# Front rewritten as contiguous pieces: L built by two engines, F·R read from PSUM, first half of the bias products behind the first transposes of L

### What does this kernel compute?

```python
h = maximum(layernorm(x), 0); x0 = h                  # (16, 512, 128)
h = h @ fc_in_w.T + fc_in_b
for _ in range(8):
    f = sigmoid(alpha)[:, None] * 0.5 * (adj @ h - h) + h @ (w * clip(d, 0, 1) @ w.T) - h + x0
    h = h + f / 8
out = x + h
```

### Which lines change?

`adj` comes as separate contiguous arrays: block column 0 in its own DMA, block row 0 in a second, then each further shell (column first); `matrices` is issued behind shell 1, and x per batch. Of L, VectorE makes the diagonal block and most of the column, ScalarE the last block of the column and the row. The powers of R up to 4 are copied by VectorE (before ScalarE), their low part is VectorE's (before GpSimd's), and the high powers are formed ahead of L's first transposes, with short dummy matmuls between (`FILL_R`). F·R goes to two PSUM banks and VectorE adds it to C from there (`FR` in SBUF is gone). The bias products are now a matrix of b times R_hi and R_lo, three matmuls for each half, and the binomial factor is applied by ScalarE as it leaves PSUM; the first half stands behind the first four transposes, and GpSimd's `Rb` and `Rb_lo` are gone. The row sums of L come with the rounding of L_hi. `lt_low(3)` on VectorE stands ahead of the normalizing and of the C terms, which are ordered anew.

```diff
+    return [[(r, s) for r in range(s, t_count)] + [(s, c) for c in range(s + 1, t_count)] for s in range(t_count)]
...
-        FR = sb("FR", [P, STEPS + 1, P])
...
-        Rb = sb("Rb", [P, 2, GIANT, P])
-        Rb_hi, Rb_lo = pair("Rb", [P, 2, GIANT, P])
-        ones_square = sb("ones_square", [P, P], F32R)
-        G = sb("G", [P, 2, GIANT * P])
+        ones_square = sb("ones_square", [P, P])
+        b_square_hi, b_square_lo = pair("b_square", [P, P])
+        G = sb("G", [P, 2, GIANT, P])
...
+        ps_fr = [ps_tp[0], ps_tp[1]]
+        ps_x0T = [ps_st[0], ps_st[1]]
...
+        ps_g = [ps_tp[0], ps_st[1]]
...
-            for s in range(T):
+            sp.dma_start(adj_sb[:, 0:T, :], adj_column0).then_inc(shell_in[0], 16)
+            sp.dma_start(adj_sb[:, T:2 * T - 1, :], adj_row0).then_inc(row_in, 16)
+            for s in range(1, T):
                 lo, hi = shell_start[s], shell_start[s] + len(shells[s])
-                sp.dma_start(adj_sb[:, lo:hi, :], adj_blocks[:, lo:hi, :]).then_inc(shell_in[s], 16)
+                sp.dma_start(adj_sb[:, lo:hi, :], adj_shells[s]).then_inc(shell_in[s], 16)
+                if s == 1:
+                    sp.dma_start(mats[:], matrices).then_inc(mats_in, 16)
             for b in range(NB):
-                sp.dma_start(xs[:, b], x_rows[:, b]).then_inc(x_in[b], 16)
-            sp.dma_start(mats[:], matrices).then_inc(mats_in, 16)
+                sp.dma_start(xs[:, b], x_rows[b]).then_inc(x_in[b], 16)
...
         def _(pool):
-            def r_low(n):
-                pool.wait_ge(R_hi_set, n + 1)
-                four = slice(1 + 4 * n, 5 + 4 * n)
-                nc.gpsimd.tensor_tensor(R_lo[:, four, :], R[:, four, :], R_hi[:, four, :].bitcast(F32),
-                                        ALU.subtract).then_inc(R_lo_set, 1)
             for k in range(T):
                 pool.wait_ge(L_hi_set, k + 1)
                 nc.gpsimd.tensor_tensor(L_lo[:, k], L[:, k], L_hi[:, k].bitcast(F32), ALU.subtract).then_inc(L_lo_set, 1)
-                if k == 1:
-                    pool.wait_ge(F_hi_set, 1)
-                    nc.gpsimd.tensor_tensor(F_lo[:], fc_sb, F_hi[:].bitcast(F32), ALU.subtract).then_inc(F_lo_set, 1)
-                    r_low(0)
-            r_low(1)
...
         def _(act):
+            def l_column(s):
+                if s == 0:
+                    act.wait_ge(gate_set, 1)
+                act.wait_ge(shell_in[s], 16)
+                nc.scalar.activation(L[:, T - 1, s, :], adj_sb[:, shell_start[s] + T - 1 - s, :], ACT.Copy,
+                                     scale=gate[:, T - 1:T]).then_inc(L_col_set, 1)
+            def l_row(s):
+                at = shell_start[s] + T - s
+                if s == 0:
+                    act.wait_ge(row_in, 16)
+                nc.scalar.activation(L[:, s, s + 1:T, :], adj_sb[:, at:at + T - 1 - s, :], ACT.Copy,
+                                     scale=gate[:, s:s + 1]).then_inc(L_row_set, 1)
+            def l_high(k):
+                act.wait_ge(L_dve_set, k + 1)
+                if k < T - 1:
+                    act.wait_ge(L_row_set, k + 1)
+                elif k:
+                    act.wait_ge(L_col_set, k)
+                nc.scalar.activation(L_hi[:, k], L[:, k], ACT.Copy, accum_out=u_col[:, k:k + 1]).then_inc(L_hi_set, 1)
...
+            def g_whole(n):
+                act.wait_ge(G_done, n + 1)
+                for j in range(1 + 4 * n, 5 + 4 * n):
+                    ins = nc.scalar.activation(G[:, j % 2, (j - 1) // 2, :], ps_g[n][:, (j - 1 - 4 * n) * P:(j - 4 * n) * P],
+                                               ACT.Copy, scale=float(comb(STEPS, j)))
+                ins.then_inc(G_set, 1)
+            r_high(0)
+            l_column(0)
+            l_row(0)
+            l_high(0)
+            lt_high(0)
+            l_column(1)
+            l_row(1)
+            l_high(1)
+            lt_high(1)
+            act.wait_ge(R_done, 4)
+            nc.scalar.activation(R[:, 5:9, :], ps_tp[1][:], ACT.Copy).then_inc(R_set, 1)
+            l_column(2)
+            l_row(2)
+            l_high(2)
+            r_high(1)
+            lt_high(2)
+            l_high(3)
+            g_whole(0)
...
             l2_high(3)
+            g_whole(1)
             z_high(0)
...
         def _(pe):
             def transpose_l(k):
-                pe.wait_ge(L_T_set, k + 1)
-                pe.wait_ge(L_act_set, 1)
+                pe.wait_ge(L_dve_set, k + 1)
+                if k < T - 1:
+                    pe.wait_ge(L_col_set, k + 1)
+                if k:
+                    pe.wait_ge(L_row_set, k)
...
-                if b:
-                    pe.wait_ge(LT_lo_set, 3)
+                pe.wait_ge(LT_lo_set, 3 + b)
...
-                pe.wait_ge(FR_set, 2)
+                pe.wait_ge(FR_used, b + 1)
...
+            def make_g(n):
+                if n:
+                    pe.wait_ge(x0T_set, NB)
+                pe.wait_ge(b_lo_set, 1)
+                pe.wait_ge(R_lo_set, n + 1)
+                four = slice(1 + 4 * n, 5 + 4 * n)
+                product(ps_g[n][:], (b_square_hi[:], b_square_lo[:]), (R_hi[:, four, :], R_lo[:, four, :]), True,
+                        True).then_inc(G_done, 1)
...
+            warm_up(FILL_R[0])
+            powers_of_r(1, 1, 1, 1)
+            warm_up(FILL_R[1])
+            powers_of_r(2, 2, 1, 2)
+            warm_up(FILL_R[2])
             pe.wait_ge(ident_set, 1)
-            warm_up(WARM_R)
-            powers_of_r(1, 1, 1, 1)
-            warm_up(WARM_R2)
+            high_powers_of_r()
             transpose_l(0)
-            powers_of_r(2, 2, 1, 2)
+            make_g(0)
             transpose_l(1)
-            l2_part(0)
+            l2_high_part(0)
+            l2_low_parts(0)
             transpose_l(2)
-            l2_part(1)
-            high_powers_of_r()
+            l2_high_part(1)
+            l2_low_parts(1)
             transpose_l(3)
-            l2_part(2)
+            l2_high_part(2)
+            l2_low_parts(2)
             fr(0)
+            fr(1)
...
         def _(dve):
-                for n, r in enumerate(range(s + 1, T if s else T - 2)):
-                    ins = nc.vector.tensor_scalar(L[:, r, s, :], adj_sb[:, at + T - s + n, :], gate[:, r:r + 1], None, ALU.mult)
-                ins.then_inc(L_T_set, 1)
-                if s < T - 1:
-                    ins = nc.vector.tensor_scalar(L[:, s, s + 1:T, :], adj_sb[:, at + 1:at + T - s, :], gate[:, s:s + 1], None,
-                                                  ALU.mult)
-                    ins.then_inc(L_set, 1)
+                for n, r in enumerate(range(s + 1, T - 1)):
+                    ins = nc.vector.tensor_scalar(L[:, r, s, :], adj_sb[:, at + 1 + n, :], gate[:, r:r + 1], None, ALU.mult)
+                ins.then_inc(L_dve_set, 1)
...
+            def add_fr(n):
+                dve.wait_ge(FR_done, n + 1)
+                add_c([(STEPS - j, ps_fr[n][:, (j - 1 - 4 * n) * P:(j - 4 * n) * P], float(comb(STEPS, j)))
+                       for j in range(1 + 4 * n, 5 + 4 * n)])
+                dve.wait_ge(C_chain, added[0])
+                nc.vector.memset(unused[:, n:n + 1], 0.0).then_inc(FR_used, 1)
...
+            powers_of_r(1, 1, 1)
+            dve.wait_ge(ones_square_set, 1)
+            nc.vector.tensor_scalar(b_square_hi[:], ones_square[:], b_col, None, ALU.mult).then_inc(b_hi_set, 1)
+            powers_of_r(2, 2, 2)
+            dve.wait_ge(b_hi_set, 1)
+            nc.vector.scalar_tensor_tensor(b_square_lo[:], ones_square[:], b_col, b_square_hi[:].bitcast(F32), ALU.mult,
+                                           ALU.subtract).then_inc(b_lo_set, 1)
+            dve.wait_ge(dt_ident_set, 1)
+            dve.wait_ge(R_set, 2)
+            add_c(in_turn(r_terms(0, 2), r_terms(1, 1), r_terms(2, 1)))
+            powers_of_r(3, 3, 4)
+            r_low(0)
...
             make_l(3)
             lt_low(1)
             statistics(0)
             statistics(1).then_inc(ln_chain, 1)
+            r_low(1)
+            lt_low(2)
...
+            lt_low(3)
             normalize(0)
-            r_terms = [c_terms(k)[:-1] for k in range(STEPS)]
-            f_term = [c_terms(k)[-1:] for k in range(STEPS)]
-            dve.wait_ge(dt_ident_set, 1)
-            dve.wait_ge(R_set, 4)
-            add_c(in_turn(r_terms[4], r_terms[6], r_terms[2]))
-            lt_low(3)
             normalize(1)
-            dve.wait_ge(FR_set, 1)
-            add_c(f_term[4] + f_term[6])
+            add_fr(0)
+            add_fr(1)
             x0T_low(0)
...
+            add_c(in_turn(r_terms(6, 7), r_terms(4, 7), r_terms(2, 2)[1:]))
             l2_low(0)
```

More of the change, by code:

```diff
@@ L40, with build @@
 WARM_UP = 20
-WARM_R, WARM_R2 = 6, 2
+FILL_R = (4, 4, 8)
 def shell_blocks(t_count):
-    return [[(s, c) for c in range(s, t_count)] + [(r, s) for r in range(s + 1, t_count)] for s in range(t_count)]
-def build(nc, x_rows, adj_blocks, columns, matrices, fc_b, out):
-    NB, T, D = x_rows.shape[1:]
```

(105 more changed lines are left out.)

18 lines of the change are left out of this document (1 added, 17 removed).

### What does the profiler show before the change?

How to read it: one execution, slowest core, us unless ns; L and a number is a source line. 1 busy time by engine, 2 the same in 40 slices (tenths; PEclk the granted TensorE clock), 3 DMA queues, 4 the chain that set the end, 5 groups by cost and what they waited for, 6 DMA issues and landing times.

```text
span 75.8 us, 1132 instructions; the slowest of 8 cores (73.9 to 75.8 us)
## 1 busy us (share of the span) xinstructions
PE 66.5 (88%) x399; PEld 58.6 (77%) x399; DVE 54.6 (72%) x144; ACT 30.4 (40%) x65; POOL 20.3 (27%) x36
## 2 busy tenths in 40 slices
PE   4890499999995499999999999999999999999930
PEld 4780487788883388988899978888799999999920
DVE  1310869999899998889999999867973780690440
ACT  6210779731746158989972300201211440440000
POOL 5270067690079700390007000330330000000000
PEclk9999999999999999999999999999999999999999
DMA  0959810000000000000000000000000000000051
GB/s 8 177 118 296 313 58 0 0 0 0 0 4 0 0 9 0 0 0 4 0 0 0 0 9 0 0 0 0 0 0 0 0 0 9 0 0 0 32 176 69
DMA packets 1877, 2.43 MB, mean 32 GB/s; under 512 B 208, under 2 KB 1360, under 8 KB 1872
## 3 DMA queue, kind: packets, MB, share of 16 engines
q1 hardware_dynamic: 1872, 2.36, 11.7%
HBM read 1.84 MB, written 0.52 MB: 31 GB/s over the span
## 4 chain that ended last, share of the span: by engine, by line
PE 76%; DMA 9%; DVE 7%; issue 2%; ACT 2%; SPq 1%; DVEq 0%
PE ps_acc L352 12%; PE ps_acc L354 11%; PE ps_acc L353 11%; DMA adj_sb<-adj_blocks 9%; PE ps_tp L352 6%; PE ps_tp L354 6%; PE ps_tp L353 6%; DVE C L635 5%; PE ps_acc L397 3%; PE ps_acc L400 3%; PE ps_st L389 3%; PE ps_st L354 3%; PE ps_st L352 3%; PE ps_st L353 3%; PE ps_acc L403 2%; PE ps_tp L434 2%
## 5 line engine op out<-in xcount | busy, mean ns | idle before, releaser
L296 ACT ACTIVATE S_hi<-S 128x256 fp32r<-128x256 f32 x12 | 5.0, 418 | 19.7 <-DVE S L610 19.7
L354 PE MATMUL ps_acc<-S_hi,L2T_lo 128*128 128x256 f32 x32 | 9.1, 284 | 0.0
L352 PE MATMUL ps_acc<-S_hi,L2T_hi 128*128 128x256 f32 x32 | 9.1, 284 | 0.0
L353 PE MATMUL ps_acc<-S_lo,L2T_hi 128*128 128x256 f32 x32 | 9.0, 282 | 0.0
L635 DVE SCALAR_TENSOR_TENSOR C<-R,C 128x128 f32<-128x128 f32 x21 | 7.7, 413 | 0.1
L208 POOL TENSOR_TENSOR L_lo<-L,L_hi 128x512 fp32r<-128x512 f32 x4 | 5.3, 1326 | 9.0 <-ACT L_hi L257 9.0
L531 DVE TENSOR_TENSOR S_lo<-S,S_hi 128x256 fp32r<-128x256 f32 (+1 forms) x14 | 7.2, 523 | 0.3 <-ACT S_hi L296 0.3
L233 POOL TENSOR_TENSOR xq<-q,xs 128x256 f32<-128x256 f32 x4 | 2.9, 736 | 12.2 <-DVE q L600 12.2
L353 PEld LDWEIGHTS ps_acc<-S_lo,L2T_hi 128*128 128x128 f32 x32 | 6.1, 190 | 0.0
L352 PEld LDWEIGHTS ps_acc<-S_hi,L2T_hi 128*128 128x128 f32 x32 | 6.1, 189 | 0.0
L354 PEld LDWEIGHTS ps_acc<-S_hi,L2T_lo 128*128 128x128 f32 x32 | 6.0, 188 | 0.0
(11 more groups left out here) (158 smaller groups left out, 187.9 us busy)
## 6 DMA issues: line engine op xcount, KB each, us to landing
xs<-x_rows SPq DMA_DIRECT2D x2, 256.0 KB, 6.9
out<-y SPq DMA_DIRECT2D x4, 128.0 KB, 2.1
adj_sb<-adj_blocks SPq DMA_DIRECT2D x1, 448.0 KB, 6.6
adj_sb<-adj_blocks SPq DMA_DIRECT2D x1, 320.0 KB, 6.9
adj_sb<-adj_blocks SPq DMA_DIRECT2D x1, 192.0 KB, 7.0
mats<-matrices SPq DMA_DIRECT2D x1, 128.0 KB, 6.9
cols<-columns SPq DMA_DIRECT2D x1, 67.0 KB, 2.2
adj_sb<-adj_blocks SPq DMA_DIRECT2D x1, 64.0 KB, 6.7
```

The costliest lines, as they stand in the source:

```text
L296: nc.scalar.activation(S_hi[(s + 1) % 2][:, t], S[:, t], ACT.Copy).then_inc(S_hi_set, 1)
L352: nc.tensor.matmul(o, a[0], b[0], start=start, stop=False)
L353: nc.tensor.matmul(o, a[0], b[1], start=False, stop=False)
L354: return nc.tensor.matmul(o, a[1], b[0], start=False, stop=stop)
```

### How long did it take before?

| what | value |
|---|---|
| time, median of 2 runs | 78.33 us (78.05 to 78.61) |
| the profiled execution: its time | 77.59 us |
| its span (slowest core; all cores) | 75.8 us (73.9 to 75.8) |
| TensorE matmul (PE) busy | 66.5 us, 88% of the span |
| VectorE (DVE) busy | 54.6 us, 72% |
| ScalarE (ACT) busy | 30.4 us, 40% |
| GpSimd (POOL) busy | 20.3 us, 27% |
| granted TensorE clock, slowest core | 0.999 |

### Did it help?

The edit saved 3.7% of the run time.

The changed kernel takes 75.27 us (median of 11 runs, 75.00 to 75.72), the kernel before 78.22 us in the same comparison: ratio 0.9633, 95% interval 0.9602 to 0.9664, faster by 2.9 us. The profiled execution took 75.00 us with a span of 73.2 us on its slowest core; the other cores span 71.7 to 72.7 us, where seven of the eight cores before lay within 0.3 us of each other.

What follows compares the result with a forecast made beforehand. The prediction took TensorE to bound the kernel from 25.7 us on, so gains came from the front or its work: -2.0 -1.8 -1.6 +0.8 +0.5 +0.7 = -3.4 us, giving 74.9 us, between 73.3 and 76.9.

Steps and rivals of the forecast that it cites:

- The wait of 2.0 us for the low part goes, so the time does: Front: TensorE's 2.01 us wait for L's last transposed low part, behind six C terms, nearly all goes: minus 2.0 us.
- Dummies and powers of R bring the higher clock level early: minus 1.8: Front: filling TensorE's 2.80 us idle gap should bring 2.4 GHz earlier for matmul groups and transposes: minus 1.8 us.
- The bound of 2.4 us: Most the earlier higher clock level could save over two groups of four 512-column matmuls and eight transposes: 2.4 us.
- The powers move ahead of L, minus 1.6, and L starts 0.8 later: Front: powers (1.06 us) and high powers (0.75 us) precede L, minus 1.6; L's transposes await R's low part, plus 0.8.
- Six bias matmuls for four, plus 0.5: Bias products on TensorE: they take six matmuls where four stood, costing plus 0.5 us.
- The first product of Z waits for L2's low part, plus 0.7: Before Z: VectorE adds eight F·R terms before x0's low parts, so Z's first product waits for L2's low part: plus 0.7 us.

### Why was the prediction right in its time, and where its steps were not?

The forecast was 74.9 us, from 73.3 to 76.9 us; 75.27 us were measured. The direction and the size are right. Most of the steps that carried the sum were not, and the time came out because errors cancelled: that part is luck.

**The main cause.** VectorE is freed from GpSimd and takes the last low part of L's transpose early. In the kernel before, with both (GpSimd's Rb work left out, one low part of R moved from GpSimd to VectorE, the new order) 1.7 us of the 2.9 us are there: ratio 0.9779 (0.9759 to 0.9799). The order alone gave nothing (1.0037), leaving out GpSimd's Rb work alone 0.4 us (0.9952), and three GpSimd operations whose results nothing reads, put back into the changed kernel, cost 2.2 us. Two chains meet at the first product of Z: TensorE's through L2, held by the low part, and VectorE's through C terms, normalizing and x0's low parts, held by GpSimd. The run with both is not the change itself (its bias products leave out the binomial factors and b), so 1.7 us is a size and not an exact share. Moving R's low part to VectorE was not run alone, so what that part would give without the new order is not shown. The slowest core hides some of the effect: on the median core the Rb work alone was worth 1.0 us and both together 2.2 us, while the order alone still gave nothing.

**"The wait of 2.0 us for the low part goes, so the time does."** The step that failed. The wait went, but its length was not its worth. With only the order changed TensorE waited 1.08, 0.39 and 0.71 us a little later instead, and the time was 78.53 us. The prediction saw six C terms take 4.33 us and read them as work. It also took TensorE as the limit from 25.7 us on, busy for all of the 12.00 us from 26 to 38 us; after the change TensorE is busy for 10.82 us of this stretch and VectorE for 11.30. The same six C terms took 1.53 us when GpSimd was quiet: 2.8 us were GpSimd's, and the sum has no term for it. The row of GpSimd beside that of VectorE would have shown it. In the kernel before the six C terms ran from 20.74 to 25.07 us, and GpSimd worked from 21.29 us to past their end:

```profile
21.29 1.29 POOL L208 TENSOR_TENSOR L_lo<-L,L_hi 128x512 fp32r<-128x512 f32 x1 [4.39 <-ACT L_hi L257]
22.55 1.32 POOL L202 TENSOR_TENSOR R_lo<-R,R_hi 128x512 fp32r<-128x512 f32 x1
23.83 2.14 POOL L221 TENSOR_TENSOR Rb<-R,b_binom 128x512 f32<-128x512 f32 x2
```

The Trainium skill (SBUF — State Buffer, section on the two separate sides) says that VectorE and GpSimd share one pair of SBUF ports as an exclusive lock: a GpSimd operation contends with a VectorE operation in a two-port mode, and, if it reads SBUF, with one that has two SBUF inputs; the one that starts first holds the pair for its whole length and the other blocks. The traces agree: 1.23 us of normalizing became 3.86 us, and a 0.17 us operation took 1.15 us and ended with GpSimd's.

**"Dummies and powers of R bring the higher clock level early: minus 1.8."** On most cores they did; on the core that sets the time they did not. One core of the changed kernel went from its first high power to F·R in 12.03 us, the slowest in 13.24 us, and their spans are 71.7 and 73.2 us. On the slowest core L2's first product fell from 4.32 to 2.83 us and the two groups of transposes by 0.4 us, but the high powers took 1.41 us in place of 0.69 us, and the first half of the bias products 1.42 us, where the second half, at the higher level, took 0.69 us. By these rows the term was about 0.5 us on the slowest core and 1.7 us on the other, an estimate. Of it the dummies alone are worth 0.4 us in the time: without them all cores were like the slowest, and the kernel took 75.64 us, a difference that is not clear of noise. With 16 dummies instead of 8 behind the third and fourth power, in TensorE's idle stretch ahead of R's low part, the time fell to 74.40 us, so most of the missing part was there to be had. The metric is the slowest of eight cores, so a gain that most cores have counts for little. The bound of 2.4 us is also low: two groups of 0.88 us and eight transposes, of which four took 1.09 us at the lower level and 0.60 us at the higher, make 2.7 us.

The Trainium skill (TensorE: Matmul & The Clock Gate, section on what is actually happening) says that the number of slow matmuls at the start differs from run to run of the same kernel; here it differs from core to core in one execution.

**"The powers move ahead of L, minus 1.6, and L starts 0.8 later."** The two terms named for the move, 1.06 and 0.75 us, add to 1.8 us; in TensorE's sequence the powers and high powers held 0.86 and 0.69 us, so 1.6 us is the better figure. They moved, but as the longer road on the slowest core: L's transposes started 1.76 us later there (10.35 us against 8.59 us), 0.7 us of which is the lower level at the high powers. The median core started them only 0.3 us later (9.34 us against 9.06 us), so 0.8 us was too little for the one and too much for the other. On the slowest core the first product of L2 started 1.9 us later (12.95 against 11.04 us): half of the bias products now stands between the transposes, 1.42 us where the powers took 0.86 us. The delay is made up by 22 us, where F·R starts at 22.18 us against 22.42 us. Adj was no longer the limit: its first column landed 4.1 us after its issue at 1.15 us, and the idle time ahead of the high powers ended with R's low part.

**"Six bias matmuls for four, plus 0.5."** The first half took 1.42 us on the slowest core (11.06 to 12.48 us), the second 0.69 us: 2.11 us against the 0.93 us of before, so the term was 1.2 us there, with 0.7 us of it due to the lower level. At one level the forecast's 0.5 us is right.

**"The first product of Z waits for L2's low part, plus 0.7."** It waited 0.62 us for just that. But the second `first_s` (x0 times the input weights) waited as well, and Z came 3.36 us after L2's end, where 1.71 us were enough before: 1.65 us lost in place of 0.7.

**Not in the sum at all.** Behind the front each matmul follows the last sooner, because tensors that the change dropped moved the rest to other SBUF addresses. With the old addresses put back the kernel took 75.77 us, 0.5 us more, and the q products' spacing went from 227.5 back to 233.4 ns. The intervals of the two ratios overlap at their ends, but the spacing moved alike on all eight cores. What in the addresses does it was not tried.

**What the errors came to.** On the slowest cores of the two profiles the front, which was to bring all 3.4 us, brought Z only 0.9 us sooner. The spans differ by 2.6 us: 0.2 us more lies in the products of Z, 0.9 us between the start of step 0 and the last matmul, and 0.6 us behind the last matmul, where the cores of one execution differ by as much (2.7 to 3.3 us before). On the median core the front did more (Z 2.5 us sooner), and the slowest core lost about 1.2 us of that to its late rise of the clock.

### What carries over to other kernels?

Before an idle time is booked as a gain, follow the other chain that ends at the same product; if it has no slack, moving one operation forward only renames the wait. Where VectorE's operations take a multiple of their usual time, look at what GpSimd does in the same microseconds, and count the move of work off GpSimd as VectorE time. On eight cores, compare the early matmuls of all of them: the slowest core decides, and eight more dummies in the last idle stretch were worth 0.9 us here.

### What did the runs show of the hardware?

- Matmul spacing depends on where the operands lie in SBUF: 233.4 against 227.5 ns for 512 columns, 118.7 or 120.0 against 117.8 ns for 256, with the same instructions and at the same clock level. It is some 0.5 us of this kernel.
- A GpSimd operation beside VectorE stopped it rather than slowing it: 8-column operations took 1.15 and 0.97 us for 0.17 us, and each ended with a GpSimd operation. GpSimd can be the one that stands: its 1.29 us subtraction took 1.98 us beside C terms.
- In one execution some cores reach the higher TensorE level before 9 us and others after 12 us, while the mean granted clock reads 1.000 for both kinds: 0.77 against 1.41 us for the same three matmuls tells them apart. One core rose and fell back early (granted clock 0.5 from 8.83 to 12.24 us).
- The level can fall in the middle of a kernel: with GpSimd's Rb work left out, one core of eight waited 1.83 us, its granted clock was 0.5 from 26.23 to 29.65 us, and it took 5.60 us for matmuls that another core did in 4.03 us. It was the slowest core of that execution.
